# Attention over graph edges: both node registers read right after the second score product, and ScalarE's selection step ahead of the copy of the turned node rows

### Which function is being tuned?

```python
h = relu(layernorm(x))
q, k, v = heads(h @ Wq.T + bq), heads(h @ Wk.T + bk), heads(h @ Wv.T + bv)   # 8 heads of 32
sim = sum(q[:, dst] * k[:, src], axis=-1) * scale        # one score per edge and head
p = exp(sim - segment_max(sim, dst)[dst])
attn = p / segment_sum(p, dst)[dst]
agg = segment_sum(attn * v[:, src], dst)                 # per destination node
x = x + agg @ Wo.T + bo
# second layer: gather, weigh by a small network of the edge, sum by destination
```

### What does the change do?

On VectorE, the two register loads for the sums of chunk c-2 were each at the head of `sums`. Both now stand right after the second product of chunk c is issued, ahead of the first scan, and `sums` takes the register as an argument. On ScalarE, `near` (the second step of the selection) stands ahead of `copy_turned`; before, it stood behind it.

```diff
-            def sums(c, h):
-                n0 = v.value_load(K.first[0:1, bass.ds(c * TILES + h * HALF, 1)], min_val=0, max_val=LAST_NODE)
+            def first_nodes(c):
+                return [v.value_load(K.first[0:1, bass.ds(c * TILES + h * HALF, 1)], min_val=0, max_val=LAST_NODE)
+                        for h in range(2)]
+
+            def sums(c, h, n0):
                 v.wait_ge(S.agg, c + 1)
                 v.wait_ge(S.sum, 2 * c + h)
...
                     multiply(c, 1, r)
+                if older:
+                    n0 = first_nodes(c - 2)
                 if past:
                     run(c - 1, (j - 1) % R, i + (j - 1) // R)
...
                 if older:
-                    sums(c - 2, 0)
-                    sums(c - 2, 1)
+                    sums(c - 2, 0, n0[0])
+                    sums(c - 2, 1, n0[1])
...
                     far(c - 1, (j - 1) % 2, 1)
+                if exists(c - 1):
+                    near(c - 1, (j - 1) % 2)
                 if two:
                     copy_turned(two[0])
                 if exists(c - 1):
-                    near(c - 1, (j - 1) % 2)
                     weigh(c - 1, (j - 1) % 2)
```

### What did one profiled run look like?

One profiled execution on the slowest core, in us unless ns is written; L12 is line 12 of the kernel. 1 busy time (PEld: TensorE's weight loads), 2 busy tenths in 40 slices (PEclk: granted clock), 3 DMA queues, 4 the chain that ended last, 5 costly groups with the idle time before them and its releaser, 6 DMA issues. The chain is left out here.

```text
span 2628.1 us, 57225 instructions
## 1 busy us (share of the span) xinstructions
PE 2143.4 (82%) x13263; PEld 1604.0 (61%) x13263; DVE 2035.0 (77%) x3897; ACT 1631.5 (62%) x5487; POOL 1627.2 (62%) x1673
## 2 busy tenths in 40 slices
PE   6966777777777777777773989999999999999997
PEld 3534455555545555555542777777777777787776
DVE  5547888888888888888873888778777878768785
ACT  2334466655566666656655777777767767667674
POOL 0137776666666666666621777767666667667672
PEclk9987999999999999999985999989888989889897
DMA  7558887777777777777732334334333334334332
GB/s 229 187 193 245 241 247 221 230 229 228 229 227 227 227 226 228 230 227 228 228 117 68 108 113 120 108 105 111 108 106 110 107 103 115 101 97 112 108 109 57
DMA packets 251841, 434.40 MB, mean 165 GB/s; under 512 B 75490, under 2 KB 164322, under 8 KB 251654
## 3 DMA queue, kind: packets, MB, share of 16 engines
q0 software_dynamic: 106496, 327.26, 43.5%
q1 hardware_dynamic: 145286, 106.48, 13.2%
HBM read 387.01 MB, written 46.55 MB: 165 GB/s over the span
## 5 line engine op out<-in xcount | busy, mean ns | idle before, releaser
L1818 POOL DMA_INDIRECT y_c<-y_table,idx_c x832 | 810.6, 974 | 436.6 <-issue 249.4
L707 POOL DMA_INDIRECT kv_f<-kv_table,idx_f x832 | 788.4, 948 | 387.2 <-issue 233.8
L2015 PE MATMUL ps_c_c<-sel_c,msg_c 128*128 128x144 f32 x1664 | 431.5, 343 | 91.8 <-DVE msg_c L1879 90.9
L2019 PEld LDWEIGHTS ps_c_c<-sel_c,msg_c 128*128 128x128 f32 x3328 | 479.9, 204 | 0.0
L2019 PE MATMUL ps_c_c<-sel_c,msg_c 128*128 128x36 f32 x3328 | 469.3, 268 | 0.0
L1935 ACT ACTIVATE turns_c<-y_c,ea_c 128x64 f32<-128x64 f32 x1664 | 418.8, 336 | 25.2 <-DMA y_c<-y_table,idx_c 12.1
L1002 PE MATMUL ps_p_f<-msg_f,sel_f 128*64 128x264 f32 x1664 | 359.2, 431 | 57.6 <-DVE msg_f L765 57.6
L2015 PEld LDWEIGHTS ps_c_c<-sel_c,msg_c 128*128 128x128 f32 x1664 | 271.2, 202 | 166.5 <-issue 147.2
L1002 PEld LDWEIGHTS ps_p_f<-msg_f,sel_f 128*64 128x64 f32 x1664 | 200.7, 152 | 197.5 <-DVE msg_f L765 82.6
L732 DVE TENSOR_TENSOR prod_f<-kv_f,ps_q_f 128x1024 f32<-128x1024 f32 x208 | 252.2, 1212 | 14.7 <-DMA kv_f<-kv_table,idx_f 14.5
L2003 PE MATMUL ps_w_c<-fc_c,hid_c 64*128 64x256 f32 x1664 | 257.8, 432 | 0.0
(11 more groups left out here) (134 smaller groups left out, 3083.4 us busy)
## 6 DMA issues: line engine op xcount, KB each, us to landing
rows_f<-dst_rows SPq DMA_DIRECT2D x208, 64.0 KB
qw_f<-q_table SPq DMA_DIRECT2D x208, 64.0 KB
kv_f<-kv_table,idx_f POOLq DMA_INDIRECT x832
y_c<-y_table,idx_c POOLq DMA_INDIRECT x832
kv_table<-pre_o SPq DMA_DIRECT2D x50, 256.0 KB, 2.0
pre_x<-in_x SPq DMA_DIRECT2D x5, 1280.0 KB, 12.5
q_table<-pre_o SPq DMA_DIRECT2D x50, 128.0 KB, 1.9
skip_table<-pre_x SPq DMA_DIRECT2D x5, 1280.0 KB, 5.3
```

The lines of the kernel that those rows point to most:

```text
L707: gp.indirect_dma_start(kv[:, r, t, :], None, kv_table, bass.IndirectOffsetOnAxis(ap=idx[:, r, t:t + 1].bitcast(U32), axis=0)).then_inc(S. ...
L1818: gp.indirect_dma_start(y[:, m, t, :], None, y_table, bass.IndirectOffsetOnAxis(ap=idx[:, m // 2, q:q + 1].bitcast(U32), axis=0)).then_inc ...
L2015: pe.matmul(ps_a[r % 2][:, 0:4 * W], msg[:, r % 2, t, 2 * P:3 * P], at[:, 0:4, :].rearrange("p k w -> p (k w)"), start=t == 0, stop=t == T ...
L2019: mm = pe.matmul(ps_a[r % 2][:, (4 + m) * W:(5 + m) * W], msg[:, r % 2, t, m * P:(m + 1) * P], at[:, 4, :], start=False, stop=t == TS - 1, ...
```

### How fast was the old version?

| | |
|---|---|
| three runs | 2632.52 us median (2628.66 to 2632.78) |
| profiled execution | 2629.91 us, its span 2628.1 us |
| VectorE busy, 300 to 1200 us (attention loop) | 767.54 us of 900 |
| TensorE matmul busy, same stretch | 682.52 us |
| ScalarE busy, same stretch | 539.74 us |
| GpSimd busy, same stretch | 606.30 us |
| granted TensorE clock, same stretch | 0.94 |
| DMA share, same stretch | 0.79 |

### Did it help?

Run time went down by 4.2%.

The kernel takes 2517.52 us (median of four runs, 2516.58 to 2522.68) against 2630.59 us before (four runs): 0.9581 of it, interval 0.9553 to 0.9608. The profiled execution took 2518.4 us, its span is 2516.1 us, 112.0 us shorter than before.

The account below looks back on a forecast made before the run. VectorE was taken to bound the attention loop. Removing 1.1 us a chunk (115 us) less 20 gave about 2538 us if the loads hide (six in ten), about 2590 if not; forecast 2555 us, range 2515 to 2610.

Parts of the forecast that it names:

- a wait that hardly came: VectorE's messages waiting for ScalarE's exponentials: every other chunk was to keep perhaps 0.4 us, 20 us off the gain.
- loads that would not hide: Unhidden case: loads start only when the product starts, the scan comes 0.7 us late; about 2590 us.
- What bounds the loop: VectorE bounds the attention loop, busy 767.5 of 900 us; nearly all its idling stands ahead of the two node sums.
- the likelier branch: VectorE takes the product in while the reduction before it runs, so the loads hide; six in ten, about 2538 us.
- the price of the pair: By the sums' pitch, the two register loads between product and scan were to need about 1.9 us.
- the other branch: Loads start only when the product starts: scan 0.7 us late, net gain 0.4 to 0.5 us, about 2590 us.
- What the second sum still waits for: On VectorE, the second node sum was to wait only for the first, put at 0.15 us.
- That every other chunk would keep 0.4 us, 20 us in all: TensorE's queries and ScalarE's two table loads still hold chunks with a node tile's second part: perhaps 0.4 us each.
- up to 0.6 us there: ScalarE's selection moved ahead of the copy returns up to 0.6 us in chunks with a node tile's second part.
- That the gathers would not stop it: GpSimd waits 1.4 us a chunk for messages, so gathers allow about 10.0 us a chunk and should not stop the gain.
- the first term: VectorE's idle time ahead of the sums: about 1.1 us a chunk can go, 115 us over 104 chunks.

### Why was the prediction right, and where its sum was off?

The direction and the range held (2517.5 us measured, near the lower end of the 2515 to 2610 given; forecast 2555). The forecast was 37 us too cautious: 20 us were taken off for a wait that hardly came, and some 17 for loads that would not hide.

1. **What bounds the loop: right.** VectorE bounded the attention loop, and the trace showed 1.26 us of idle time a chunk ahead of its two node sums. Nearly all of that idle time was the two register loads, one ahead of each sum. After the change 0.19 us of it is left, the scan behind the second score product, where the loads now stand, waits 0.08 us more, and the loop's pitch fell from 11.23 to 10.23 us a chunk: 103 of the 113 us. This is the main cause of the measured outcome. It was tested from both sides. The same two loads put as a pair right ahead of the first sum kept 1.51 us of idle time a chunk and made the kernel 0.8% slower than before (2654.3 us); moved behind the product without ScalarE's new order they gave 2551.9 us, 0.9692 of the time before where the whole change gives 0.9581, about three quarters of the gain.

2. **Whether the loads hide behind the product: the likelier branch was right, and the price of the pair was too high.** The prediction gave six in ten that VectorE takes the second score product in while the reduction before it still runs, so that the loads behind it hide. The trace after shows it: the pair is recorded from 669.6 to 671.0 us, the reduction runs from 669.46 and the product only from 670.60. The Trainium skill, page "Advanced Engine Details and Errata", section "Sequencer Loop", says that the sequencer pushes an engine instruction into a queue, where it waits, and that it starts a control instruction itself; the trace agrees, with a load 0.9 us ahead of the start of a product that precedes it in the program. The pair was priced at 1.9 us, twice the 0.94 us between the starts of the two sums; it lasts 1.4, since that pitch also holds the sum's own register instructions (0.23 us in the trace before, from the end of the load to the start of the sum). Every fourth chunk, where a copy that waits for the reduction stands ahead of the product, shows the other branch: there the loads start with the product and the scan comes 0.32 us late, not the 0.7 that was feared. The average over the two branches moved the forecast up by some 17 us (2538 to 2555).

3. **What the second sum still waits for: right.** Its wait for the first sum was put at 0.15 us; in the trace it is 0.13 to 0.21 us, 0.17 on average.

4. **That every other chunk would keep 0.4 us, 20 us in all: this step failed.** In the chunks with the second part of a node tile, VectorE's messages were to go on waiting that long for ScalarE's exponentials. It was read from one row, a chunk in which the messages waited 0.40 us. That chunk was one of ten in 79. Each of the ten followed a set of TensorE's queries that took 2.9 to 3.7 us where 2.00 is usual, that is, a fall of TensorE's clock (granted 0.50); the other chunks with a node tile's second part had no such wait. In the kernel after, the messages wait in two chunks of 78, for 1.8 us together.

5. **What ScalarE's new order is worth: "up to 0.6 us there" came near the average, and not by the way it was argued.** The step of the selection moved ahead of the copy was to return up to 0.6 us in chunks with a node tile's second part. Alone the order changed nothing (2629.5 us, 1.0004), since VectorE then seldom reached the messages before the exponentials were ready. On top of the moved loads it is worth 34 us (29 by the ratios to the kernel before), 0.6 to 0.7 us for each of the 49 node tiles. Its link with the clock was missed. With the loads moved and the old order, TensorE's granted clock fell to 0.50 (1.2 GHz) during the queries in eleven chunks of 76, each of which then waited about 1.6 us for the exponentials. Eight matmuls that fill a part of TensorE's wait ahead of these queries took VectorE's waits for the exponentials from 18.1 to 1.2 us in 800 and the kernel from 2551.9 to 2534.9 us, with the old order still in place. With the same filling under the new order the kernel took 2520.4 us, still 14.5 us less. So a third to a half of the order's worth goes through the falls of the clock (11 of 29 us by the ratios, 17 of 34 by the times). Of the rest a part is a small direct delay of the messages (3.8 us in 800), and where the rest lies isn't shown.

6. **That the gathers would not stop it: right, by a small margin.** They were put at about 10.0 us a chunk, from a pitch of 11.4 before; with the 11.23 of the scans it would have been 9.8. The loop now runs at 10.23. GpSimd is busy for 595.6 us of 800 and idle for 194.5 in which it waited for nothing that the profile shows, and its wait for the messages fell from 111.5 us in 900 to 8.1 in 800.

Of the 113 us, some 7 us in the profiled pair lie in the convolution, which was not changed and varies by more from one profiled execution to another. So it is in part luck that the first term alone, 1.1 us a chunk or 115 us, comes out at the measured time (2632.5 less 115 is 2517.5): the loop gave 1.00 us a chunk.

What stays open: after the change TensorE still waits about 2 us for scores in every second chunk, and between 300 and 1100 us the clock fell within the queries in one chunk. Why the same wait is followed by a fall so often under the old order of ScalarE isn't settled. In the trace with the loads moved and the old order, that wait too stands in every second chunk, but the falls come in groups: long queries start at 540.9, 563.0, 585.2, 607.2 and 670.8 us, and again 338 us later each, at 878.8, 900.9, 923.2, 945.1 and 1008.7. That suggests that the moment at which the wait comes decides, so that the order's worth would change with the loop's pitch; no run tested it.

### What carries over to other kernels?

In this kernel two register loads right ahead of the instruction that needs them cost VectorE 1.3 us of idle time a chunk, and next to nothing (0.08 us) behind a long instruction that the queue could take in early; so place such loads behind work that waits for nothing still running, and count the cover: here two loads (1.4 us) fit and four cost the whole gain. When the bounding engine gets faster, look at what it will now reach too early, and change that with it: the reorder on ScalarE was worth nothing before and some 30 us after. GpSimd's own waits say how much is left: in this loop about 0.1 us a chunk (8.1 us over 78), so further savings on VectorE should be small until the gathers are faster; that was not tried.

### What did the runs show of the hardware that was not expected?

VectorE's two register loads began 1.0 us before the start of the product that precedes them in the program, and they did not where a copy with a wait on the reduction stood ahead of that product (0.32 us lost).

A part of what a reorder on ScalarE was worth went through TensorE's clock: with the loads moved and ScalarE's old order, a wait of about 2 us for scores was followed in eleven chunks of 76 by a fall from 2.4 to 1.2 GHz in the middle of the next queries (3.35 instead of 2.00 us in the one shown). Filling 1.06 us of that wait with eight matmuls whose results are not used raised the mean granted clock of the stretch from 0.97 to 1.00 and saved 17 us (11 by the ratios to the kernel before), although TensorE is not the engine that bounds the loop.
